# Sorting un-normed rows with their mean and scale, and norming the tiles on VectorE

### What is the reference?

```python
def _L0_gnn_ref(H, A_tilde, W):
    d_inv_sqrt = jnp.sum(A_tilde, axis=1) ** (-0.5)
    A_norm = d_inv_sqrt[:, None] * A_tilde * d_inv_sqrt[None, :]
    return jax.nn.relu(A_norm @ H @ W)

def _L0_ffn_ref(x, router_w, router_b, W1, b1, W2, b2):      # 32 experts, hidden size 32
    idx = jnp.argmax(xf @ router_w.T + router_b, axis=-1)
    h = jax.nn.relu(jnp.einsum('nd,ndh->nh', xf, W1[idx]) + b1[idx])
    return jax.nn.relu(jnp.einsum('nh,nhd->nd', h, W2[idx]) + b2[idx])

x = x + _L0_gnn_ref(_layernorm(x), adj, W)          # adj is 8192 x 8192, float32
x = x + _L0_ffn_ref(_layernorm(x), ...)
```

### Which lines change?

A row in the sorted buffer held the normed row, the un-normed row and the row's number (257 words). It now holds the un-normed row, its mean, its scale and its number (131 words). VectorE norms each tile after it is read back, two groups ahead of the transposes. The ring of tiles grows from 5 to 8, all fetched at the start, later ones six groups ahead instead of three. ScalarE's queue fetches the weights of groups 0 and 1 before the tiles; SyncE's queue begins with group 2 at the place where it began with group 0. The first group comes after product 128 instead of 129.

```diff
-    WIDE = 2 * D + 1
+    STAT = D
+    ID = D + 2
+    WIDE = D + 3
...
-    FIRST_GROUP = PLACED + 8
+    FIRST_GROUP = PLACED + 7
...
-        TILE_RING = 5
+        TILE_RING = 8
...
+        BY_ACT = 2
+
+        def load_weights(eng, kind, k):
+
+            if k == (0 if kind == mybir.EngineType.Activation else BY_ACT):
+                eng.wait_ge(f_tile_experts, 1)
+            if k >= RING:
+                eng.wait_ge(r_o, k - RING + 1)
...
-            for k in range(GROUPS):
-                at = PLACED + 9 + 2 * k if k < RING else max(PLACED + 9 + 2 * RING, FIRST_GROUP + AHEAD + k - RING + 2)
+            for k in range(BY_ACT, GROUPS):
+                if k < RING:
+                    at = PLACED + 9 + 2 * (k - BY_ACT)
+                else:
+                    at = max(PLACED + 9 + 2 * (RING - BY_ACT), FIRST_GROUP + AHEAD + k - RING + 2)
...
@@ ScalarE, group(k) @@
                 if k == 0:
+                    for i in range(BY_ACT):
+                        load_weights(act, mybir.EngineType.Activation, i)
                     for i in range(ROW_RING):
                         act.wait_ge(rows_sorted[i], 16 * B * len(range(i, NR, ROW_RING)))
...
-                if TILE_RING <= k + 3 < GROUPS:
-                    act.wait_ge(r_res, k + 3 - TILE_RING + 1)
+                later = k + TILE_RING - 2
+                if TILE_RING <= later < GROUPS:
+                    act.wait_ge(r_res, later - TILE_RING + 1)
...
@@ VectorE @@
-                layer_norm(k, x1_of(n), y_of(n), f_y)
+                layer_norm(k, x1_of(n), y, f_y)
+                if n < NR:
+                    nc.vector.tensor_copy(row_of(n)[:, :, STAT:STAT + 1], mv[:, :, 0:1])
+                    nc.vector.tensor_copy(row_of(n)[:, :, STAT + 1:ID], rstd[:, k % 2, :].unsqueeze(2))\
+                        .then_inc(f_row, 1)
...
+            def norm_tiles(k):
+
+                dve.wait_ge(tile_in[k % TILE_RING], 16 * (k // TILE_RING + 1))
+                here = tile[k % TILE_RING]
+                for j in range(TG):
+                    ins = nc.vector.tensor_scalar(y_tile[k % 2][:, j, :], here[:, j, 0:D], here[:, j, STAT:STAT + 1],
+                                                  here[:, j, STAT + 1:ID], ALU.subtract, ALU.mult)
+                ins.then_inc(r_normed, 1)
+
             def group(k):
+                if k == 0:
+                    norm_tiles(0)
                 if k < GROUPS:
                     dve.wait_ge(r_turned, k + 1)
                     if k >= 2:
                         dve.wait_ge(r_z, k - 1)
                     nc.vector.tensor_copy(y_tile_t[k % 2], rt[:, :]).then_inc(r_t, 1)
+                if k == 0:
+                    norm_tiles(1)
+                if k + 2 < GROUPS:
+                    norm_tiles(k + 2)
                 if k >= 2:
                     k -= 2
                     dve.wait_ge(r_o, k + 1)
...
@@ TensorE, group(k) @@
                 if k < GROUPS:
-                    pe.wait_ge(tile_in[k % TILE_RING], 16 * (k // TILE_RING + 1))
+                    pe.wait_ge(r_normed, k + 1)
                     if k >= 1:
                         pe.wait_ge(r_t, k)
                     for j in range(TG):
-                        ins = nc.tensor.transpose(rt[:, P * j:P * j + P], tile[k % TILE_RING][:, j, 0:D], ident[:, :])
+                        ins = nc.tensor.transpose(rt[:, P * j:P * j + P], y_tile[k % 2][:, j, :], ident[:, :])
```

More of the change, by code:

```diff
@@ L225, in x1_of @@
         def x1_of(n):
-            return row_of(n)[:, :, D:2 * D] if n < NR else x1[:, n % 2, :, :]
+            return row_of(n)[:, :, 0:D] if n < NR else x1[:, n % 2, :, :]
         y = spare(6, 0, B * D).rearrange("p (b d) -> p b d", b=B)
-        def y_of(n):
-            return row_of(n)[:, :, 0:D] if n < NR else y
         hot_t = [spare(5, k * B * P // 2, B * P // 2).bitcast(BF16)[0:3 * E, :] for k in range(2)]
@@ L288, in gnn_ffn_kernel @@
                 for k in range(TILE_RING)]
+        at_y = TG * WIDE * TILE_RING
+        y_tile = [prod_flat[:, at_y + TG * D * k:at_y + TG * D * k + TG * D].rearrange("p (k f) -> p k f", k=TG)
+                  for k in range(2)]
+        assert at_y + 2 * TG * D <= 11 * ROWS
         cut2 = [SLOTS2 * HB * ROWS]
@@ L359, in gnn_ffn_kernel @@
         f_y = sem("f_y")
+        f_row = sem("f_row")
         f_y_turned = sem("f_y_turned")
@@ L385, in gnn_ffn_kernel @@
         tile_in = [sem(f"tile_in{i}") for i in range(TILE_RING)]
+        r_normed = sem("r_normed")
         r_turned = sem("r_turned")
@@ L396, in gnn_ffn_kernel @@
         block = ctx.enter_context(nc.Block())
+        BY_ACT = 2
[4 more added lines that the diff above has]
+                eng.wait_ge(r_o, k - RING + 1)
+            _, experts_of = nc.values_load_multi_w_load_instructions(
+                tile_expert[0:1, TG * k:TG * k + TG], engines=[kind], min_val=0, max_val=E - 1)
+            for j, e in enumerate(experts_of):
+                eng.dma_start(weights[(TG * k + j) % WEIGHTS],
+                              pack[:, j // 2][bass.ds(e, 1)].rearrange("o p f -> (o p) f"))\
+                    .then_inc(weights_in[k % RING], 16)
         @block.sync
@@ L439, in _ @@
                 for k in loads_at.get(i, []):
-                    load_weights(k)
+                    load_weights(sp, mybir.EngineType.SP, k)
             for n in range(NR, STRIPS):
@@ L482, in add_quarters @@
                 pool.tensor_tensor(part_q[:, :], pairs[:, :, 0], pairs[:, :, 1], ALU.add).then_inc(sums_part, 1)
-            pool.memset(no_row[:, 0:2 * D], 0.0).then_inc(sort_set, 1)
-            pool.memset(no_row[:, 2 * D:WIDE].bitcast(I32), NOWHERE).then_inc(sort_set, 1)
+            pool.memset(no_row[:, 0:ID], 0.0).then_inc(sort_set, 1)
+            pool.memset(no_row[:, ID:WIDE].bitcast(I32), NOWHERE).then_inc(sort_set, 1)
             pool.wait_ge(sort_set, 2)
@@ L536, in _ @@
                     pool.wait_ge(rows_sorted[n % ROW_RING], 16 * B * (n // ROW_RING))
-                pool.iota(row_of(n)[:, :, 2 * D:WIDE].bitcast(I32), pattern=[[1, B], [1, 1]], base=ROWS * ffn[n],
+                pool.iota(row_of(n)[:, :, ID:WIDE].bitcast(I32), pattern=[[1, B], [1, 1]], base=ROWS * ffn[n],
                           channel_multiplier=B).then_inc(f_numbered, 1)
                 pool.wait_ge(f_numbered, n + 1)
+                pool.wait_ge(f_row, n + 1)
                 pool.wait_ge(f_placed, n + 1)
@@ L654, in group @@
                     ins.then_inc(r_hid, 1)
-                if TILE_RING <= k + 3 < GROUPS:
-                    act.wait_ge(r_res, k + 3 - TILE_RING + 1)
-                    act.dma_start(tile[(k + 3) % TILE_RING], sorted_v[k + 3]).then_inc(tile_in[(k + 3) % TILE_RING], 16)
+                later = k + TILE_RING - 2
+                if TILE_RING <= later < GROUPS:
+                    act.wait_ge(r_res, later - TILE_RING + 1)
+                    act.dma_start(tile[later % TILE_RING], sorted_v[later]).then_inc(tile_in[later % TILE_RING], 16)
             def experts(n, quarter):
@@ L772, in message @@
                 chain(nc.vector.tensor_tensor(x1_of(n), xs[:, k % 2, :, :], x1_of(n), ALU.add))
-                if n > NR:
+                if n > 0:
                     dve.wait_ge(f_y_turned, n)
-                layer_norm(k, x1_of(n), y_of(n), f_y)
+                layer_norm(k, x1_of(n), y, f_y)
[3 more added lines that the diff above has]
+                        .then_inc(f_row, 1)
             def route(n):
@@ L861, in group @@
                     nc.vector.tensor_copy(out_row[:, TG * k:TG * k + TG],
-                                          tile[k % TILE_RING][:, :, 2 * D:WIDE].bitcast(U32).rearrange("p k o -> p (k o)"))
+                                          tile[k % TILE_RING][:, :, ID:WIDE].bitcast(U32).rearrange("p k o -> p (k o)"))
                     nc.vector.scalar_tensor_tensor(res[k % RES_RING].rearrange("p (v c f) -> p v c f", v=2, c=2),
                                                    two[:, :, 0:2 * D].rearrange("p v (c f) -> p v c f", c=2), 0.0,
-                                                   tile[k % TILE_RING][:, :, D:2 * D]
+                                                   tile[k % TILE_RING][:, :, 0:D]
                                                    .rearrange("p (v c) f -> p v c f", v=2), ALU.max, ALU.add)\
@@ L976, in flip @@
                 for b in range(B):
-                    ins = nc.tensor.transpose(pm[:, b * P:b * P + P], y_of(n)[:, b, :], ident[:, :])
+                    ins = nc.tensor.transpose(pm[:, b * P:b * P + P], y[:, b, :], ident[:, :])
                 ins.then_inc(f_y_turned, 1)
```

### What does the profiler show before the change?

The page is one execution under the profiler, slowest core; times in us unless marked ns, Lnnn a source line. Parts: engine busy times, 40 slices in busy tenths (PEclk is TensorE's granted clock), DMA queues, the critical chain, the costliest instruction groups (busy, mean ns, idle before and its releaser), DMA issues.

```text
span 1181.4 us, 14909 instructions
## 1 busy us (share of the span) xinstructions
PE 1043.9 (88%) x4660; PEld 775.7 (66%) x4660; DVE 738.7 (63%) x1412; ACT 680.3 (58%) x2208; POOL 201.7 (17%) x312
## 2 busy tenths in 40 slices
PE   0224578899999999999999999999999999998988
PEld 0123467688888888888888888864555454444556
DVE  4666677767778686866768675536665665323444
ACT  5878888888889687876778676611111110022333
POOL 1000000000000000001101010023322332127774
PEclk9967869999999999999999999999999999998989
DMA  9999999999999988989999989678889888899930
GB/s 376 429 427 428 427 407 412 402 414 397 418 396 384 389 334 342 364 311 370 344 389 355 367 321 336 234 251 304 285 302 304 303 290 299 285 348 340 342 124 19
DMA packets 76944, 400.70 MB, mean 339 GB/s; under 512 B 10140, under 2 KB 32894, under 8 KB 60480
## 3 DMA queue, kind: packets, MB, share of 16 engines
q1 hardware_dynamic: 53280, 355.93, 78.6%
q0 software_dynamic: 11616, 32.13, 8.1%
q10 hardware_dynamic: 11968, 11.68, 3.1%
HBM read 376.55 MB, written 25.24 MB: 340 GB/s over the span
## 4 chain that ended last, share of the span: by engine, by line
PE 66%; DMA 16%; ACT 11%; DVE 3%; issue 2%; SPq 0%; POOL 0%; ACTq 0%; POOLq 0%; DVEq 0%
PE bank L923 39%; PE bank L938 19%; DMA raw<-in_adj 12%; ACT discard L595 10%; DMA prod<-sorted_rows 3%; PE bank L969 1%; PE bank L983 1%; PE banks_two L1066 1%; PE bank L1082 1%; DMA raw<-in_pack 1%; PE banks_two L1050 1%; PE bank L1038 1%; PE bank L977 1%; ACT root L582 1%; DVE turned L722 1%
## 5 line engine op out<-in xcount | busy, mean ns | idle before, releaser
L595 ACT ACTIVATE discard<-raw 128x512 bf16<-128x512 f32 x920 | 564.9, 616 | 56.3 <-DMA raw<-in_adj 55.4
L923 PE MATMUL bank<-turned,g 128*128 128x256 f32 x2120 | 485.9, 385 | 9.1 <-DVE turned L722 8.8
L923 PEld LDWEIGHTS bank<-turned,g 128*128 128x128 f32 x2120 | 407.3, 193 | 66.8 <-DVE turned L722 10.4
L722 DVE STREAM_TRANSPOSE turned<-raw 128x1024 f32<-128x1024 f32 x265 | 308.2, 1210 | 54.9 <-DMA raw<-in_adj 53.3
L938 PE MATMUL bank<-turned,g 128*128 128x512 f32 x608 | 286.2, 609 | 0.8 <-ACT prod L577 0.8
L938 PEld LDWEIGHTS bank<-turned,g 128*128 128x128 f32 x608 | 109.6, 193 | 107.2 <-issue 104.4
L595 ACT ACTIVATION_READ_ACCUMULATOR discard<-raw 128x1 f32 x920 | 172.6, 188 | 0.0
L479 POOL TENSOR_TENSOR pairs<-part 128x16 f32<-128x16 f32 x32 | 6.7, 208 | 672.9 <-ACT discard L595 672.9
L923 PE MATMUL bank<-prod,g 128*128 128x256 f32 x464 | 115.1, 393 | 4.2 <-DVE prod L722 4.2
L923 PEld LDWEIGHTS bank<-prod,g 128*128 128x128 f32 x464 | 91.0, 198 | 18.7 <-DVE prod L722 5.8
L553 POOL DMA_INDIRECT out<-raw,turned x88 | 87.6, 996 | 46.2 <-issue 25.7
(11 more groups left out here) (132 smaller groups left out, 656.6 us busy)
## 6 DMA issues: line engine op xcount, KB each, us to landing
raw<-in_adj SPq DMA_DIRECT2D x128, 2048.0 KB, 10.3
turned<-in_adj_t SPq DMA_DIRECT2D x152, 512.0 KB, 4.9
sorted_rows<-no_row POOLq DMA_DIRECT2D x22, 514.0 KB, 14.5
prod<-sorted_rows ACTq DMA_DIRECT2D x22, 514.0 KB, 8.1
xs<-in_x POOLq DMA_DIRECT2D x32, 256.0 KB, 6.9
raw<-in_pack SPq DMA_DIRECT2D x88, 80.5 KB
out<-raw,turned POOLq DMA_INDIRECT x88
turned<-in_L_ffn_W POOLq DMA_DIRECT2D x2, 512.0 KB, 7.9
```

The source lines that it names most:

```text
L595: nc.scalar.activation(discard[:, k % 2, :], raw[:, n % RAW, i, :], ACT.Copy, accum_out=part[:, s % 2, u, i, q:q + 1])\
L722: nc.vector.transpose(dst, src[:, :, :, p[2] % TQ, :]).then_inc(piece_turned, 1)
L923: ins = nc.tensor.matmul(bank[:, HROWS * u:HROWS * u + HROWS], g[:, t, b, :], slot(p)[:, b, :], start=(b == groups[0] and i in opens), sto ...
```

### What were the times without the change?

| | |
|---|---|
| time, median of 3 runs | 1181.41 us (1179.26 to 1184.11) |
| profiled execution | 1183.15 us, span 1181.4 us |
| TensorE matmul busy | 1043.9 us (88%) |
| VectorE busy | 738.7 us (63%) |
| ScalarE busy | 680.3 us (58%) |
| DMA | 400.70 MB, 339 GB/s on average |
| reading the sorted tiles back | 22 x 514 KB on ScalarE's queue |
| filling the sorted buffer first | 22 x 514 KB on GpSimd's queue |

### What was predicted before the run?

The prediction took TensorE to bound the kernel wherever the change acts. Its terms, 4.9 + 2 + 2.5 + 1 - 2.5, save about 8 us, giving 1173.5 us, from 1167 to 1181.

### What happened to the run time?

About level: a run takes 0.41% more time than it did.

The kernel after takes 1187.11 us (median of 10 runs, 1185.12 to 1189.24), the kernel before 1181.94 us (median of 10, 1179.26 to 1184.44). The ratio is 1.0041, with a 95% interval of 1.0031 to 1.0051: the change makes the kernel slower by about 5 us. The profiled execution has a span of 1185.1 us, against 1181.4 us before.

What follows compares the result with a forecast made beforehand.

Steps and rivals of the forecast that it cites:

- TensorE bounds the kernel wherever the change acts: Whole changed stretch: TensorE busy 220 of 220 us during the fill, so only its idle time in the groups can be won.
- 4.9 us of waits for weights: Groups: three TensorE waits for expert weights, nearly all removed by fetching two groups' weights on another queue.
- 2 of the 2.9 us of waits for tiles: Groups: five TensorE waits for tiles, cut by about 2 us through half-size tiles fetched six groups ahead.
- the 5.6 us that the low clock had cost: 1060 to 1140 us: about 11 us ran at the lower clock; fewer stalls should return about half, 2.5 us.
- The new waits on VectorE: Groups: norms in front of the residual, strip 14's message and routing, and the first tile's norm cost about 2.5 us.
- What one group less behind the last product saved: Behind the last product: one group fewer there was to save about 1 us.
- the first eight tiles land no faster than five did: Start of groups: VectorE's norm waits, residual holds up outputs, stalls lower the clock; about 1188 us, slower given 0.08.

### Why was the prediction wrong?

**The main cause.** The kernel after is slower because GpSimd's stores of the sorted rows, 88 indirect DMAs issued one behind the other at 1.31 us, start 8.2 us later (1062.9 instead of 1054.7 us), and they and GpSimd's closing drain behind them now end the program. With a quarter of those stores left out, and all else as in the change, the kernel took 1178.7 us instead of 1187.1. With nothing of the change but stores that begin late (at 1068.6 us, later still than after the change), the kernel before went from 1182.0 to 1193.1 us.

**How much slack there was.** In its closing GpSimd has a drain, which ended 7.2 us after the record of the last store in the kernels before and after, and in four variants that were run with all 88 stores: the weights back on SyncE's queue, the norm behind the residual, both of these, and the kernel before with late stores. (With a quarter of the stores left out it was 5.4 us.) In the kernel before the drain ended at 1176.8 us, 4.4 us ahead of SyncE, which came to the closing last, at 1181.2. A start 8.2 us later overruns this by 3.8 us, and 1181.4 + 3.8 is 1185.2; the span is 1185.1. From the first store to the end of the span are 122.2 us in the kernel after; in those four variants, in this order, the same length, put behind their first stores, gives 1180.7, 1182.5, 1178.3 and 1190.8 us, and the spans were 1180.9, 1181.9, 1177.8 and 1191.3 us. The Trainium skill, in "Perfetto Trace Analysis", section "DMA Instruction — SWDGE (GPSIMD)", says that the profiler's end of such an instruction is when its descriptors are written and not when the data has moved. This case agrees: SyncE, which waits for the completion of every store, was held until 1178.7 us in the kernel after, 1.1 us beyond the end of the last record at 1177.6. But the data was not what the end waited for: the program then stood until GpSimd's drain ended at 1184.8 us. Why that drain takes so long is not shown.

**The step that failed: "TensorE bounds the kernel wherever the change acts".** It was true of the groups and not of the end. The forecast counted TensorE's idle time alone and never asked who else was full. The profile of before had the answer: GpSimd is listed with 60.75 busy us in the 80 us from 1060 to 1140, 76%, which looks like room; but these are 62 instructions, and the gaps of 0.3 us between them are "issue", so 62 x 1.31 us is 81 us. The engine was full, needed 114.8 us for its 88 stores from the first residual on, and only the time of the first residual could move its end. The change moved it.

**Why the first residual came later.** Two parts of the change were tested, both at the start of the groups:

- Fetching the first two groups' weights on ScalarE's queue put eight fetches ahead of the tiles; the forecast put the price of this move at nothing. The first tile landed 8.6 to 9.4 us after its issue in the three traces with that order, and 3.7 and 5.4 us after in the two without. TensorE waited 5.7 us for its norm, and its granted clock was 0.50, the lower of its two levels, in the 2.3 us after that wait. With the weights back on SyncE's queue alone the kernel took 1184.0 us. The Trainium skill, in "DMA: Bandwidth & Descriptors", section "Queues, rings and completion order", says that each DMA engine takes the descriptors of one queue in their order. These five traces agree with that, 8.6 to 9.4 us against 3.7 and 5.4; that the order is all of it is not shown (see what stays open).
- The norm two groups ahead stood in front of the residual, and VectorE ran them in the order of the program. TensorE had the first output at 1059.3 us; VectorE was at norms that waited for tiles 3 and 4 (counted from 0) and made the residual at 1061.4, 2.1 us later (0.1 us in the kernel before). With this order changed as well as the weights' the kernel took 1178.5 us, 0.3% under the kernel before.

A third part was not tested by itself: with eight tiles to fetch instead of five, ScalarE was still issuing fetches until 1056.5 us, and TensorE waited 1.1 us for its first activation.

The two that were tested do not simply add up: 3.1 and 2.4 us alone (the 2.4 within the noise), 8.6 us together. One trace each leaves open how much of that is the early tile making the norm's place matter more.

**The terms of the sum.** The forecast took 4.9 us of waits for weights and 2 of the 2.9 us of waits for tiles off TensorE's path. Neither wait is left on TensorE, but the wait for the tiles only moved to VectorE, and TensorE met it as the 5.7 us for the first norm. Half of the 5.6 us that the low clock had cost was to come back. From 1060 to 1140 the clock did rise from 0.93 to 0.98; but from 1020 to 1060 it fell from 1.00 to 0.96, behind the long wait, and from 1140 on from 0.96 to 0.93. The share missing to full speed, times the length and summed over the three stretches, is about 6.4 us after and 7.2 us before, so some 0.9 us came back instead of 2.5. The new waits on VectorE were mis-sized: 2.5 us were forecast, and TensorE's waits for VectorE's norms, copies and residuals grew by about 9 us (5.7 + 2.1 + 1.5 + 1.3 against 1.0 + 0.6). Of these the 2.1 us again go back to the stores: VectorE had waited 4.3 us for a buffer that they had not yet freed. What one group less behind the last product saved, 1 us in the forecast, no run isolates. So even TensorE's path gained only 1.5 us instead of 8.

**The rival that was named.** That "the first eight tiles land no faster than five did", VectorE sits at a norm and the residual behind it holds up the outputs, for 1188 us, is nearly the story and the time, and a slower kernel had too small a chance, 0.08. What it had wrong is the last link. It looked for the loss in stalls and a lower clock of TensorE, and the loss came through the stores that wait for the residual.

**What stays open.** The start of the stores varies in the kernel before too: 1054.7 us in one trace and 1060.1 us in another. With the latter and the full 88 stores the end would be 1060.1 + 122.2 = 1182.3 us. The first tile of the kernel before, with no weights ahead of it but twice as large, also came as late as 9.0 and 8.7 us after its issue in two traces, and at most 6.0 us after in the other. So the kernel before is at the edge of the same limit in some executions, and the 8.2 us are the difference of two traces, not of two averages. In the three traces whose code is that of the kernel before up to there, the first residual began at 1053.2, 1056.8 and 1058.6 us; in the two whose code is that of the kernel after, at 1061.4 and 1062.2. That it came later is thus seen in every pair of them, by 2.8 us at least; by how much on average is not.

### What carries over to other kernels?

An engine that issues many small operations is full when its busy time plus its "issue" gaps fill the stretch, whatever its share says; its end is then its first start plus a fixed length, so look at what a change does to that first start, even if the engine does little. Before moving fetches to another queue, ask what stands behind them there: the first item of a pipeline should not queue behind what is needed later. On each engine, put work that others wait for ahead of work that merely runs ahead. Look also at what an engine does in the closing of the program: here GpSimd's drain took 7.2 us beyond its last store.

### What did the hardware show that was not expected?

The tiles of half the bytes (262 KB instead of 514 KB) did not land at twice the rate. In the kernel after, VectorE's first norms began at 1048.6, 1051.5, 1054.4, 1058.0 and 1060.3 us, about 2.9 us apart; in the kernel before, the first transposes of tiles 1 to 3 began at 1048.3, 1051.2 and 1055.1 us, about 3.4 us apart. Both have 512 rows to fetch; whether that sets the pace, or the issuing below, no run here shows. And ScalarE was held by the issuing alone. In the kernel after its first three tile fetches took 0.4 to 0.8 us each to issue and the other five 2.1 to 3.5 us each, 16.5 us in all; in the five traces with eight tiles it took 11.7 to 17.3 us, in the three with five tiles 6.2 to 8.6. So its first activation of the groups began at 1056.6 us, and TensorE waited 1.1 us for it:

```profile
1041.83 3.24 ACTq L655
...
1045.10 2.53 ACTq L655
```

```profile
1040.02 16.51 ACTq L655 DMA_DIRECT2D prod<-sorted_rows  x8
1056.63 1.23 ACT L665 ACTIVATE raw<-bank,raw 32x128 f32<-32x128 f32 x4 [35.97 <-issue]
```
